# Setup of a two-layer transformer kernel: FP4 gate and up weights quantised in one pass, modulation in wide operations, silu ahead of the late loads' issue

### Which function is being tuned?

```python
mod = (_silu(L0_c) @ L0_wmod).reshape(L0_c.shape[0], 6, 1, -1)
sa, ca, ga, sb, cb, gb = (mod[:, 0], mod[:, 1], mod[:, 2], mod[:, 3], mod[:, 4], mod[:, 5])
ga = (2 * (ga >= 0) - 1) * jnp.maximum(jnp.abs(ga), 0.25)
gb = (2 * (gb >= 0) - 1) * jnp.maximum(jnp.abs(gb), 0.25)
h = _layernorm(x, axis=-1) * (1 + ca) + sa
x = x + ga * _L0_attn_ref(h, ...)
h = _layernorm(x, axis=-1) * (1 + cb) + sb
x = x + gb * _L0_ffn_ref(h, ...)
...        # the same for layer 1, with its own c and wmod

def fp4_quant_dequant(x):          # BLOCK = 16; of w_gate, w_up (352 x 128), w_down (128 x 352)
    xb = x.reshape(shape[:-1] + (shape[-1] // BLOCK, BLOCK))
    scale = jnp.max(jnp.abs(xb), axis=-1, keepdims=True) / 6.0
    scale = jnp.maximum(scale, jnp.float32(1e-12))
    xn = xb / scale
    idx = jnp.searchsorted(_MID, jnp.abs(xn))
    q = _GRID[idx] * jnp.sign(xn) * scale
    return q.reshape(shape)
```

### Which lines change?

The gate and up weights lie in one tile of 128 x 2 x 3 x 128 and are quantised together, in one pass of 768 columns. The third piece of each has 96 rows; its other 32 partitions are filled with the first 32 rows of the weights by one more load for each, and are not read afterwards. The modulation of both layers and both halves is made by one operation for each step, on 4 x 32 columns. ScalarE computes silu and the exponential after its SOON loads and before it issues its LATE loads.

```diff
-        w4 = [load("s_w4g", [P, 3, P], None, own=lsb), load("s_w4u", [P, 3, P], None, own=lsb)]
+        w4 = load("s_w4gu", [P, 2, 3, P], None, own=lsb)
         w4d = load("s_w4d", [P, FI], d["w4d"], when=NOW, own=lsb)
-        for tile, src in zip(w4, (d["w4g"], d["w4u"])):
+        for w, src in enumerate((d["w4g"], d["w4u"])):
             for c, (a, m) in enumerate(FCH):
-                NOW.append((tile[0:m, c, :], src[a:a + m, :]))
+                NOW.append((w4[0:m, w, c, :], src[a:a + m, :]))
+            NOW.append((w4[m:P, w, c, :], src[0:P - m, :]))
...
-        am, sc, rs = (lsb(f"s_{n}", [P, 24]) for n in ("am", "sc", "rs"))
-        xn, ex, tt = (lsb(f"s_{n}", [P, 384]) for n in ("xn", "ex", "tt"))
+        am, sc, rs = (lsb(f"s_{n}", [P, 48]) for n in ("am", "sc", "rs"))
+        xn, ex, tt = (lsb(f"s_{n}", [P, 6 * P]) for n in ("xn", "ex", "tt"))
...
@@ scalar
-            act.wait_ge(cleared, 1)
-            start(act, 1, LATE, k.late)
             act.wait_ge(loaded, nload)
             for l in range(2):
                 last = nc.scalar.activation(silu_c[l][:], cT[l][:], ACT.Silu)
             last.then_inc(act_made, 1)
             nc.scalar.activation(k.negA[:], k.alog[:], ACT.Exp).then_inc(act_made, 1)
+            act.wait_ge(cleared, 1)
+            start(act, 1, LATE, k.late)
 
             act.wait_ge(soon, nsoon + 32)
@@ tensor
+            pe.wait_ge(quant_done, 1)
             for w in range(2):
-                pe.wait_ge(quant_done, w + 1)
                 for c, (a, m) in enumerate(FCH):
-                    last = nc.tensor.transpose(ps_t[:, w, a:a + m], w4[w][0:m, c, :], k.ident[0:m, 0:m])
-            pe.wait_ge(quant_done, 3)
+                    last = nc.tensor.transpose(ps_t[:, w, a:a + m], w4[0:m, w, c, :], k.ident[0:m, 0:m])
+            pe.wait_ge(quant_done, 2)
@@ vector
-            for c, (a, m) in enumerate(FCH):
-                for w in range(2):
-                    link(quantise(nc, link, w4[w][0:m, c, :], am[0:m, 0:8], sc[0:m, 0:8], rs[0:m, 0:8],
-                                  xn[0:m, 0:P], ex[0:m, 0:P], tt[0:m, 0:P]))
-            dve.sem_inc(quant_done, 2)
+            link(quantise(nc, link, w4[:].rearrange("p w c f -> p (w c f)"), am[:], sc[:], rs[:], xn[:], ex[:], tt[:]))
+            dve.sem_inc(quant_done, 1)
...
             for l in range(2):
-                link(nc.vector.tensor_copy(k.mod[:, l, :, :].rearrange("p a b -> p (a b)"), ps_mod[:, l, 0:6 * NB]))
-                for half in range(2):
-                    scale, gt = k.mod[:, l, 3 * half + 1, :], k.mod[:, l, 3 * half + 2, :]
-                    nc.vector.tensor_scalar(scale, scale, 1.0, None, ALU.add)
-
-                    link(nc.vector.tensor_scalar(gate[:], gt, 0.0, 2.0, ALU.is_ge, ALU.mult))
-                    link(nc.vector.tensor_scalar(gate[:], gate[:], 1.0, None, ALU.subtract))
-                    link(nc.vector.scalar_tensor_tensor(size[:], gt, -1.0, gt, ALU.mult, ALU.max))
-                    link(nc.vector.scalar_tensor_tensor(gt, size[:], 0.25, gate[:], ALU.max, ALU.mult))
+                last = nc.vector.tensor_copy(k.mod[:, l, :, :].rearrange("p a b -> p (a b)"), ps_mod[:, l, 0:6 * NB])
+            link(last)
+            scale, gt = (k.mod[:].rearrange("p l (h j) n -> p j (l h) n", j=3)[:, j, :, :] for j in (1, 2))
+            nc.vector.tensor_scalar(scale, scale, 1.0, None, ALU.add)
+
+            link(nc.vector.tensor_scalar(gate[:], gt, 0.0, 2.0, ALU.is_ge, ALU.mult))
+            link(nc.vector.tensor_scalar(gate[:], gate[:], 1.0, None, ALU.subtract))
+            link(nc.vector.scalar_tensor_tensor(size[:], gt, -1.0, gt, ALU.mult, ALU.max))
+            link(nc.vector.scalar_tensor_tensor(gt, size[:], 0.25, gate[:], ALU.max, ALU.mult))
```

More of the change, by code:

```diff
@@ L179, in setup @@
         ps_t = lctx.enter_context(nc.psum_tensor("ps_t", [P, 3, 512], F32))
-        am, sc, rs = (lsb(f"s_{n}", [P, 24]) for n in ("am", "sc", "rs"))
-        xn, ex, tt = (lsb(f"s_{n}", [P, 384]) for n in ("xn", "ex", "tt"))
+        am, sc, rs = (lsb(f"s_{n}", [P, 48]) for n in ("am", "sc", "rs"))
+        xn, ex, tt = (lsb(f"s_{n}", [P, 6 * P]) for n in ("xn", "ex", "tt"))
         silu_c = [lsb(f"s_silu_c{l}", [P, NB]) for l in range(2)]
-        gate, size = lsb("s_gate", [P, NB]), lsb("s_size", [P, NB])
+        gate, size = lsb("s_gate", [P, 4, NB]), lsb("s_size", [P, 4, NB])
         loaded, soon = sem("s_loaded"), sem("s_soon")
```

### What did one profiled run look like?

One profiled execution on the slowest core, in us unless ns is written; L12 is line 12 of the kernel. 1 busy time (PEld: TensorE's weight loads), 2 busy tenths in 40 slices (PEclk: granted clock), 3 DMA queues, 4 the chain that ended last, 5 costly groups with the idle time before them and its releaser, 6 DMA issues. The chain is left out here.

```text
span 2190.3 us, 43092 instructions
## 1 busy us (share of the span) xinstructions
PE 1900.2 (87%) x13297; PEld 1335.7 (61%) x13297; DVE 1664.8 (76%) x3502; ACT 1267.4 (58%) x2398; POOL 806.0 (37%) x716
## 2 busy tenths in 40 slices
PE   3774999999859999999999997989998998587886
PEld 2442666666547777777777775666666665354543
DVE  5664888888758777877877865788788787388886
ACT  1442666666666676677667643555555555366663
POOL 0332444344435545555555551221221121055453
PEclk9997999999969999999999998999999999699998
DMA  6565322222100000000000000000000000000000
GB/s 220 159 177 145 88 86 83 84 83 85 49 1 1 1 1 0 0 0 0 0 0 0 0 1 1 0 0 0 0 0 0 0 0 0 1 10 17 17 14 20
DMA packets 108130, 73.50 MB, mean 34 GB/s; under 512 B 13432, under 2 KB 104784, under 8 KB 107440
## 3 DMA queue, kind: packets, MB, share of 16 engines
q1 hardware_dynamic: 104344, 66.63, 10.5%
q10 hardware_dynamic: 3736, 6.25, 0.8%
HBM read 45.57 MB, written 27.26 MB: 33 GB/s over the span
## 5 line engine op out<-in xcount | busy, mean ns | idle before, releaser
L1171 POOL TENSOR_TENSOR b_hidlow<-b_hid,b_hidhigh 128x512 fp32r<-128x512 f32 x272 | 350.9, 1290 | 335.7 <-ACT b_hidhigh L1214 335.7
L898 ACT ACTIVATE a_prob<-a_t 128x512 f32<-128x512 f32 x384 | 208.4, 595 | 117.5 <-PE a_t L780 117.5
L1234 ACT ACTIVATE b_act_g<-b_g 128x512 f32<-128x512 f32 x272 | 162.3, 597 | 167.3 <-PE b_c L1127 164.4
L937 DVE TENSOR_REDUCE a_negmax<-a_s 128x4 f32<-128x1024 f32 (+1 forms) x192 | 231.7, 1219 | 23.9 <-PE a_s L759 23.9
L1345 DVE TENSOR_TENSOR b_gu<-b_act_g,b_u 128x512 f32<-128x512 f32 x256 | 174.6, 682 | 91.5 <-ACT b_act_g L1234 91.5
L713 POOL TENSOR_SCALAR_AFFINE_SELECT a_prob<-a_prob 128x512 f32<-128x512 f32 (+1 forms) x192 | 150.3, 813 | 247.0 <-DVE a_mparts L945 244.2
L1214 ACT CAST b_hidhigh<-b_hid 128x512 fp32r<-128x512 f32 x272 | 167.7, 616 | 45.0 <-DVE b_hid L1354 44.0
L1354 DVE TENSOR_TENSOR b_hid<-b_gu,b_c 128x512 f32<-128x512 f32 x256 | 174.3, 681 | 4.2
L1703 POOL TENSOR_TENSOR c_adtu<-upto,c_adt 128x512 f32<-128x512 f32 x64 | 64.7, 1042 | 259.3 <-DVE c_adt L1782 259.3
L1138 PE MATMUL b_out<-b_hidhigh,b_wdhigh 128*128 128x512 f32 x272 | 154.1, 567 | 1.4 <-POOL b_hidlow L1171 1.4
L1538 PE MATMUL c_p<-wconv,c_hpad 128*128 128x256 f32 x512 | 121.8, 387 | 0.0
(11 more groups left out here) (340 smaller groups left out, 4925.2 us busy)
## 6 DMA issues: line engine op xcount, KB each, us to landing
parts_q<-a_partq SPq DMA_DIRECT2D x128, 128.0 KB, 2.3
a_qst<-parts_q SPq DMA_DIRECT2D x128, 128.0 KB
a_kst<-parts_k SPq DMA_DIRECT2D x256, 48.0 KB
parts_k<-a_partk SPq DMA_DIRECT2D x48, 128.0 KB, 2.4
a_kst<-parts_k SPq DMA_DIRECT2D x128, 32.0 KB
out<-xT SPq DMA_DIRECT2D x16, 256.0 KB, 2.0
xT<-in_xT ACTq DMA_DIRECT2D x1, 2048.0 KB, 13.3
xT<-in_xT SPq DMA_DIRECT2D x1, 2048.0 KB, 15.8
```

The source lines that it names most:

```text
L898: nc.scalar.activation(out, src, ACT.Exp, scale=float(HD) ** -0.5).then_inc(exp_done, 1)
L937: nc.vector.tensor_reduce(out, src, X, ALU.max, negate=True).then_inc(max_done, 1)
L1171: nc.gpsimd.tensor_tensor(hidp[1][:, slot, :], hid[:, (p + s) % 2, :], hidp[0][:, slot, :].bitcast(F32), ALU.subtract).then_inc(hlow_done, 1)
L1234: nc.scalar.activation(act_g[:, (p + s) % 2, :], ps_g[(p + s) % 2][:], ACT.Silu).then_inc(silu_done, 1)
```

### What were the times without the change?

| | us |
|---|---|
| median of 3 runs | 2190.9 |
| lowest, highest | 2188.02, 2191.17 |
| the profiled execution, its own time | 2192.35 |
| its span | 2190.3 |
| busy in the span: PE, DVE, ACT, POOL | 1900.2, 1664.8, 1267.4, 806.0 |
| granted TensorE clock, mean of the span | 0.957 |

### What was expected?

VectorE, last to arrive in the setup, was taken as the bound: 8.7 us saved in quantising and 2.5 in modulation, less 0.44 for the start, net 10.7; 2190.9 less 10.7, about 0.3 given back, gives 2180.5 us, range 2176.5 to 2185.0.

### Did it help?

The kernel needs nearly the same time, 0.44% less.

| | us |
|---|---|
| before, median of 6 executions (lowest, highest) | 2190.65 (2188.02, 2191.17) |
| after, median of 6 executions (lowest, highest) | 2180.84 (2178.21, 2182.68) |
| ratio, with its 95% interval | 0.9956 (0.9944 to 0.9969) |
| span of the profiled execution, before, after | 2190.3, 2178.8 |
| granted TensorE clock of that execution, before, after | 0.957, 0.956 |

A forecast was written before the change was run, and what follows sets the result against it.

The forecast's parts named there:

- The total of 2180.5 us forecast: Whole kernel: 2190.9 us less 10.7 us in the setup, with about 0.3 us given back.
- the 0.3 us set aside for a wait: Whole kernel: about 0.3 us of the 10.7 us setup gain was expected to be given back.
- Full-width operations at 0.97 us each: VectorE's gate and up quantising: five full-width operations at 768 columns take about 0.97 us each, 4.9 us together.
- The forecast of 8.7 us saved: VectorE's gate and up quantising: 54 operations become 9, taking 6.9 instead of 15.6 us.
- Modulation in 7 operations instead of 22, 2.5 us saved: VectorE's modulation in the setup: 22 operations, 20 dominated by fixed cost, become 7; 4.7 us becomes 2.2.
- A start 0.44 us later: Setup loads: one more load per queue ahead of the last wmod delays the start by one issue, 0.44 us.
- the forecast of 10.7 us for the setup: Setup: net gain of 10.7 us from quantising and modulation less the later start; VectorE ends near 29.5 us.
- ScalarE's late issue as a near tie: Setup: 12.4 us of issuing moves to about 16 to 28.5 us, just inside VectorE's end; could cost about 1 us.
- the landing of x: Setup loads: the halves of xT land by about 27 us.
- The new order of silu: ScalarE in the setup: not the limit; silu now comes after the first loads, at about 13 us.
- The granted clock, forecast as the strongest danger: Later stages: a deeper clock dip worth 0.6%, 13 us, would bring 2193 us; slower was given 0.04.

### Why was the prediction right?

**The main cause, shown.** VectorE is the last engine to finish the setup, before and after the change, and the next stage begins right behind it. Quantising gate and up in one pass of 768 columns takes 6.96 us instead of 15.59, and the modulation in 7 operations instead of 22 takes 1.97 us instead of 4.67. The first matmul behind the setup starts at 29.21 us instead of 40.53, and the 11.32 us are the sum of the two. With the six pieces put back into the changed kernel it starts at 37.65 us, with the narrow modulation put back at 32.32. The later stages together took 2149.6 us, against 2149.8. So the profiled execution became 11.5 us shorter, and the medians differ by 9.8.

**The total of 2180.5 us forecast, 2180.84 measured: right, and in part by luck.** The setup gained 0.6 us more than forecast and the 0.3 us set aside for a wait was not paid, but the medians came 1.5 us short of the setup's gain. These errors nearly cancel.

**Full-width operations at 0.97 us each, from a slope between 128 and 352 columns: right.** They took 0.94 to 0.96 us, the two cheaper ones 0.56 against 0.55. The forecast of 8.7 us saved stands against 8.63. The fixed cost is what the merging removes: six operations of 0.29 us (0.28 for the reduction) become one of 0.96. In the Trainium skill, the page "VectorE: DVE Perf Modes", in its section on the TRN2 errata, gives an fp32 tensor_tensor of N columns (N + 151) / 0.96 ns; that is 291, 524 and 957 ns at 128, 352 and 768 columns, and the traces agree (0.29, 0.52 to 0.53 and 0.96 us). The same section advises tiles of at least 512 elements to spread that cost, which the six pieces of 128 were below.

**Modulation in 7 operations instead of 22, 2.5 us saved: right** (2.70).

**A start 0.44 us later, because one more load on each queue stands ahead of the last modulation weights, for which VectorE waits: did not come.** VectorE started at 12.47 us in both. The step took VectorE's start to follow the time of issue. It does not do so here. Over the six traces (before, after and the four variants) ScalarE issued its load of these weights between 4.17 and 5.46 us, and VectorE started between 12.31 and 12.91 us with no relation to it: the earliest issue, in the old kernel with the new order, went with 12.54 us, and the latest, in the changed kernel with the old order, with 12.57 us. What sets the landing was not found. This term makes 0.44 of the 0.6 us by which the forecast of 10.7 us for the setup fell short of 11.3; the modulation makes most of the rest.

**ScalarE's late issue as a near tie, from 16 to 28.5 us, where VectorE was to end at 29.5: wrong in size.** It ran from 12.48 to 23.28 us, 5.6 us before VectorE's end. Three things were missed. The table load for silu came before the wait for the loads (10.43 us), not after it. The issuing did not wait for silu and the exponential to end but ran beside them: it began 0.01 us after silu started. And the old duration of 12.4 us held a stall of 6.87 us at one load of 128 KB, which does not move along with the start: it ended at 22.4 us before and at 22.3 after. So nothing of the 1 us that this tie might have cost was paid. Nearer to VectorE's end is the landing of x, forecast for about 27 us: the later of its two halves was issued at 10.12 us and took 16.0 us to land, which makes 26.1 us, 2.8 us before VectorE ended.

**The new order of silu: needed, but only together with the rest.** The prediction said that ScalarE was no limit and gave the new order no share in the gain. With the old order put back into the changed kernel VectorE waits 1.3 us for the exponential and 3.8 us for the modulation products, the first matmul comes at 34.17 us, and the time is 2185.78 us (ratio to before 0.9982, 0.9973 to 0.9991). With only the new order in the old kernel nothing moves (40.58 us, ratio 0.9997, 0.9988 to 1.0006), because VectorE was still busy quantising when the products were ready. Without the new order about 5 of the 11.3 us would have been lost.

**The granted clock, forecast as the strongest danger, by a dip worth 13 us: the time goes with it, but by little.** Over 83 timed executions of the changed kernel, the kernel before and four variants, one straight line fits with one slope for all: 0.001 of mean granted clock is worth 0.91 us (standard error 0.09). The executions lay between 0.953 and 0.961. The six of the changed kernel had a mean of 0.9555 and 33 of the kernel before 0.9577, which by that slope is 2.0 us; at equal clock the line puts the changed kernel 11.3 us ahead (standard error 0.6). That agrees with the setup's 11.32, and would account for the measured medians differing by only 9.8. It is a fit over executions of two sets, the changed kernel in one and the others in the other, and not an experiment; whether the change itself lowers the clock was not tested.

**What stays open.** With the narrow modulation put back the setup ends 8.2 us earlier than before the change, but the time falls by only 4.0 us, and by 5.6 at equal clock (standard error 0.5). In its trace experts, state space and FP4 together took 3.5 us more than in the kernel before, with the same work. Its granted clock was 0.955, against 0.957, which by the slope is 1.8 of the 3.5 us. What takes the rest was not found. In the other variants the setup's gain and the gain at equal clock differ less: 6.4 and 5.9 us with the old order put back, 2.9 and 2.3 with the six pieces put back, 0.0 and 0.3 with the new order alone. So the rule that a microsecond of setup is a microsecond of time holds here to within about 0.6 us in four cases of five, and in one it misses by 2.6 us.

### What carries over to other kernels?

Where one engine works through a setup chain without a break and the next stage starts behind it, count its small dependent operations: at 128 columns more than half of an operation's 0.29 us is fixed cost, and merging nine operations done six times each into nine done once on 768 columns (0.96 us for a full-width one) gave back 8.6 us. Before shortening the last engine, look at when its inputs from the others are ready: the reordering was worth nothing alone and 5 us in the changed kernel. For changes of half a per cent read the start of the next stage in the trace beside the total times. Between the traces the first loads landed up to 0.6 us apart, which shifts that start, but the total times of one kernel varied by 4 to 10 us.

### What did the runs show of the hardware?

A stall in issuing did not go by the size of the load at which it showed, and a later start of the list did not move its end. SyncE stalled 7.03 us before and 7.54 us after, at a load of 4 KB, and ScalarE 6.87 and 5.40 us, at one of 128 KB, where 1088 KB were issued in 0.43 to 0.45 us. SyncE's two, before and after:

```profile
15.33 7.03 SPq L194 DMA_DIRECT2D convw_bc<-in_convw_bc  x1
```

```profile
14.85 7.54 SPq L195 DMA_DIRECT2D convw_bc<-in_convw_bc  x1
```

All four ended between 22.3 and 22.4 us. In each of the six traces the stalls of the two queues ended within 0.1 us of each other, between 21.7 and 22.6 us. So a late list that starts 1.5 us later may end no later. What ends the stall was not tested, nor whether it belongs to these two loads or to what was issued ahead of them: it showed at the same two in all six traces.

A reciprocal costs far more by the column than the others: 0.20 us at 8, 0.29 at 22 and 0.45 at 48 values a partition, about 6 ns each, where a full-width tensor_tensor pays about 1.05 between 128 and 768 columns.

ScalarE issued loads while it computed: the first late load was issued at 12.48 us, 0.01 us after silu had started, and the exponential's table load (12.84 us) ran beside further issues.
